# Stacked queries and keys filled from the SBUF buffer of their parts, without the copy in DRAM

**Profile.** How to read it: one execution, slowest core, us unless ns; L and a number is a source line. 1 busy time by engine, 2 the same in 40 slices (tenths; PEclk the granted TensorE clock), 3 DMA queues, 4 the chain that set the end, 5 groups by cost and what they waited for, 6 DMA issues and landing times.

```text
span 1929.0 us, 30803 instructions
## 1 busy us (share of the span) xinstructions
PE 1692.5 (88%) x10360; PEld 673.6 (35%) x10360; DVE 1624.6 (84%) x2819; ACT 1171.0 (61%) x2115; POOL 553.9 (29%) x406
## 2 busy tenths in 40 slices
PE   3567679868899998999899998999899989998997
PEld 1124224422253334433343334333443335322222
DVE  7998898999999899998999899998999686264561
ACT  5011234435755686658655776668655876798885
POOL 1000145322432153304431253304340343154000
PEclk9878789978999999999999999999999999999979
DMA  8443632363227422662227322752145122410210
GB/s 310 134 143 105 186 110 77 117 182 112 91 76 235 137 77 67 183 189 68 83 92 229 112 88 66 213 166 87 55 151 159 37 66 71 110 45 18 77 32 24
DMA packets 164667, 220.89 MB, mean 115 GB/s; under 512 B 11360, under 2 KB 111200, under 8 KB 164512
## 3 DMA queue, kind: packets, MB, share of 16 engines
q1 hardware_dynamic: 163360, 214.74, 36.5%
q10 hardware_dynamic: 1152, 4.19, 0.6%
HBM read 177.61 MB, written 41.16 MB: 113 GB/s over the span
## 4 chain that ended last, share of the span: by engine, by line
PE 52%; DVE 12%; issue 7%; ACT 7%; POOL 2%; DMA 0%; DVEq 0%; SPq 0%; ACTq 0%; POOLq 0%
PE psX L1615 9%; PE psX L1589 9%; PE psX L1590 8%; PE psX L1490 6%; DVE ring L1221 4%; PE psX L1597 4%; PE psX L1545 4%; ACT psX L1104 4%; PE psX L1569 3%; DVE psX L1411 2%; PE psX L1553 2%; ACT pair L1128 2%; PE psX L1628 2%; PE psX L1560 1%; POOL U L974 1%
## 5 line engine op out<-in xcount | busy, mean ns | idle before, releaser
L1128 ACT ACTIVATE pair<-psX 128x512 f32<-128x512 f32 x1024 | 543.8, 601 | 232.6 <-PE psX L1590 229.8
L1221 DVE SCALAR_TENSOR_TENSOR ring<-rho,cj,edges 128x1024 f32<-128x1024 f32 x448 | 601.3, 1386 | 13.7 <-DMA edges<-edge_d 5.6
L964 POOL TENSOR_SCALAR pair<-pair 128x1024 f32<-128x1024 f32 x256 | 309.3, 1217 | 690.3 <-ACT pair L1128 689.5
L1590 PE MATMUL psX<-absent,identb 128*128 128x512 fp8e4 x1024 | 393.5, 384 | 0.0
L1411 DVE CUSTOM_DVE_ANT_0 psX<-psX,absrow 128x1024 f32<-128x1024 f32 x256 | 310.6, 1231 | 88.4 <-PE psX L1569 88.2
L1104 ACT ACTIVATE psX<-psX,mcol 128x1024 f32<-128x1024 f32 x256 | 279.2, 1091 | 100.2 <-DVE mcol L1411 98.5
L1490 PE MATMUL psX<-ring,vp 128*32 128x512 f32 x2048 | 278.9, 659 | 58.9 <-DVE ring L1221 54.8
L1589 PE MATMUL psX<-qs,ks 96*128 96x512 f16 (+1 forms) x768 | 298.0, 388 | 24.4 <-ACT psX L1104 11.1
L1615 PE MATMUL psX<-pair,vals 128*32 128x512 f32 x2048 | 277.2, 607 | 3.8 <-ACT pair L1128 2.1
L974 POOL TENSOR_TENSOR U<-U,chunk 128x512 f32<-128x512 f32 x112 | 179.3, 1601 | 163.0 <-DVE chunk L1439 161.5
L1597 PE MATMUL psX<-pair,ones 128*32 128x512 f32 x1024 | 144.1, 620 | 38.4 <-POOL pair L964 19.7
(11 more groups left out here) (152 smaller groups left out, 1785.3 us busy)
## 6 DMA issues: line engine op xcount, KB each, us to landing
edges<-edge_d SPq DMA_DIRECT2D x112, 512.0 KB, 3.3
rho<-rows_d SPq DMA_DIRECT2D x64, 512.0 KB, 5.7
absrow<-absent_d SPq DMA_DIRECT2D x64, 256.0 KB, 2.6
xb<-xs_d SPq DMA_DIRECT2D x32, 512.0 KB, 5.1
parts_d<-hilo SPq DMA_DIRECT2D x32, 512.0 KB, 3.1
xs_d<-xb SPq DMA_DIRECT2D x24, 512.0 KB, 3.2
ks<-parts_d SPq DMA_DIRECT2D x36, 256.0 KB, 5.8
present<-present_d SPq DMA_DIRECT2D x64, 128.0 KB, 2.1
```

What stands on the lines that cost most here:

```text
L964: nc.gpsimd.tensor_scalar(tile, tile, math.exp(CLIP), math.exp(-CLIP), ALU.min, ALU.max).then_inc(s_clip, 1)
L1128: nc.scalar.activation(pair[:, 2 * (m % 2) + h // 2, (h % 2) * HALF:(h % 2 + 1) * HALF], slot(use), ACT.Exp)\
L1221: nc.vector.scalar_tensor_tensor(g_buf(stage), rho_buf(("rho", b, h)), cj[:, b % 2, jt, h:h + 1], edge, ALU.max, ALU.mult).then_inc(s_mul, 1)
L1590: mm(o, identb[:, :], absent[:, jt, cols], start=False, stop=True).then_inc(s_xw, 1)
```

**Old kernel.**

| what | value |
|---|---|
| time, median of 3 runs | 1931.45 us (1929.66 to 1932.43) |
| the profiled execution, its own time | 1931.07 us |
| its span in the profile | 1929.0 us |
| TensorE busy | 1692.5 us, 88% |
| VectorE busy | 1624.6 us, 84% |
| ScalarE busy | 1171.0 us, 61% |
| store of the parts, xcount, KB each, us to landing | x32, 512.0 KB, 3.1 |
| loads of stacked keys of 256 KB (`ks`) | x36, 5.8 us to landing |
| moved by DMA | 220.89 MB, mean 115 GB/s |
| TensorE waiting for VectorE's tiles of layer 0 (`ring`, L1221) | 54.8 us |
| TensorE waiting for stacked keys | 5.2 us in 2 waits |

**Computes.**

```
def _L2_gnn_ref(x, adj_matrix, Wq, bq, Wk, bk, Wv, bv, Wo, bo, gamma, beta):
    q = (x @ Wq.T + bq).reshape(B, N, H, Dh).transpose(0, 2, 1, 3)     # H = 4, Dh = 32
    k, v = ...                                                         # likewise
    scores = einsum(q, k) / sqrt(Dh), clipped to -10..10, then -10 where adj == 0
    attn = softmax(scores within each chunk of 128 keys)
    out = (attn @ v summed over the chunks) @ Wo.T + bo + x, then a layer norm

def _L3_gnn_ref(x, adj, wq, bq, wk, bk, wv, bv, wo, bo):
    scores = jnp.where(adj == 0, -inf, einsum(q, k) / sqrt(HD))        # HD = 32
    out = (softmax(scores) @ v) @ wo.T + bo

x = _layernorm(x + _L0_gnn_ref(...))
x = _layernorm(x + _L1_gnn_ref(...))
x = _layernorm(x + _L2_gnn_ref(...))
x = _layernorm(x + _L3_gnn_ref(...))
```

**Change tried.** The copy in DRAM (`parts_d`) and its stage `part` are gone. Each stacking now takes 12 DMAs, one for each head and part, straight from `hilo` to its 32 rows, where it took 3. The semaphores are renamed and count 192 for a stacking. ScalarE writes `hi` of a projection only when the stackings of the one before it have landed, the second half of the layer-3 queries among them; before, it waited for the store of the parts. The plan has new durations (stack 4.3 instead of 1.4 us of issue, 3.6 instead of 3.8 us to landing) and four new offsets.

```diff
-TWO_AT = 432.85
+TWO_AT = 432.96
-TILE_STEP = 2.88
-L1_STEP = 2.59
+TILE_STEP = 2.93
+L1_STEP = 2.98
-LAST_AHEAD = 94.93
+LAST_AHEAD = 102.36
...
-            step(t1 + 3.0, ("part", layer, b, i), ("lo", layer, b, i), when(b, "sc", layer, b - 1, 0, 0))
             if layer == 2:
-                step(t1 + 3.0, ("stack", 2, b, i), ("part", 2, b, i), *operands_free(2, b, 2 * NT))
+                step(t1 + 3.0, ("stack", 2, b, i), ("lo", 2, b, i), *operands_free(2, b, 2 * NT))
...
-                elif name == "part":
-                    l, b, m = key
-                    sp.wait_ge(*freed((("q", "k")[m], l, b)))
-                    if b:
-                        sp.wait_ge(*filled(("sc", l, b - 1, 0, 0)))
-                    sp.dma_start(parts_d[l - 2, m, :, :, :, :].rearrange("c h d n -> (h d) c n"), hilo[:, m, :, :])\
-                        .then_inc(s_part[m], 16)
...
-                    sp.wait_ge(s_part[m], 16 * parts[l, b])
+                    sp.wait_ge(*freed((("q", "k")[m], l, b)))
                     dst = operand(m, l, b)
-                    for r, part in enumerate(((0, 0, 1), (0, 1, 0))[m]):
-                        sp.dma_start(dst[r * HD:(r + 1) * HD, :, cols],
-                                     parts_d[l - 2, m, part, :, :, cols].rearrange("h d n -> d h n")).then_inc(done, 16)
+                    for h in range(4):
+                        for r, part in enumerate(((0, 0, 1), (0, 1, 0))[m]):
+                            sp.dma_start(dst[r * HD:(r + 1) * HD, h, cols], hilo[h * HD:(h + 1) * HD, m, part, cols]).then_inc(done, 16)
...
                     if seq.parts_before(l, b):
-                        act.wait_ge(s_part[m], 16 * parts[seq.parts_before(l, b)])
+                        l0, b0 = seq.parts_before(l, b)
+                        for done in [s_stack2[m]] if l0 == 2 else [s_k3] if m else s_q3:
+                            act.wait_ge(done, STACKED * (b0 + 1))
```

More of the change, by code:

```diff
@@ L32 @@
 ROWS = 3 * HD
+STACKED = 16 * 3 * 4
 EXP_LN_SET = 6
@@ L61 @@
     "pool": dict(clip=1.15, ad=1.35, res=2.35),
-    "sp": dict(gx=0.5, rowd=0.5, rho=0.5, edge=0.5, adjn=0.5, absd=0.5, abl=0.5, ld=0.5, st=0.5, part=0.5, stack=1.4, stack2=1.4, prst=0.5, prl=0.5, mrd=1.2,
+    "sp": dict(gx=0.5, rowd=0.5, rho=0.5, edge=0.5, adjn=0.5, absd=0.5, abl=0.5, ld=0.5, st=0.5, stack=4.3, stack2=4.3, prst=0.5, prl=0.5, mrd=1.2,
                eds=0.5, loads=3.0),
@@ L65 @@
 TAIL = {"pe": 0.18, "act": 0.11, "dve": 0.09, "pool": 0.05, "sp": 0.0}
-LANDING = dict(adjt=8.0, eds=3.5, loads=6.0, gx=4.0, rowd=2.5, rho=5.5, edge=4.0, adjn=4.0, absd=3.0, abl=3.0, ld=4.5, st=3.5, part=5.5, stack=3.8, stack2=3.5, prst=3.0, prl=2.6, mrd=2.5)
+LANDING = dict(adjt=8.0, eds=3.5, loads=6.0, gx=4.0, rowd=2.5, rho=5.5, edge=4.0, adjn=4.0, absd=3.0, abl=3.0, ld=4.5, st=3.5, stack=3.6, stack2=3.6, prst=3.0, prl=2.6, mrd=2.5)
 def width(stage):
@@ L248, in project @@
             use(t1, (m, layer, b), ("lo", layer, b, i), x)
-            step(t1 + 1.0, ("hi", layer, b, i), (m, layer, b), when(older, "part", *(older or ()), i), when(not older, "mul", 0, 1, NT - 1, 3),
+            step(t1 + 1.0, ("hi", layer, b, i), (m, layer, b), when(older, "stack", *(older or ()), i),
+                 ("stack2", *older) if older and older[0] == 3 and not i else None, when(not older, "mul", 0, 1, NT - 1, 3),
                  when(not older, "eds", NT - 1))
             step(t1 + 2.0, ("lo", layer, b, i), ("hi", layer, b, i))
-            step(t1 + 3.0, ("part", layer, b, i), ("lo", layer, b, i), when(b, "sc", layer, b - 1, 0, 0))
             if layer == 2:
-                step(t1 + 3.0, ("stack", 2, b, i), ("part", 2, b, i), *operands_free(2, b, 2 * NT))
+                step(t1 + 3.0, ("stack", 2, b, i), ("lo", 2, b, i), *operands_free(2, b, 2 * NT))
             elif i:
-                step(t1 + 3.0, ("stack", 3, b, 1), ("part", 3, b, 1), *operands_free(3, b - 1, 2 * NT))
+                step(t1 + 3.0, ("stack", 3, b, 1), ("lo", 3, b, 1), *operands_free(3, b - 1, 2 * NT))
             else:
-                step(t1 + 3.0, ("stack", 3, b, 0), ("part", 3, b, 0), *queries_free(b, NT))
-                step(t1 + 30.0, ("stack2", 3, b), ("part", 3, b, 0), *queries_free(b, 2 * NT))
+                step(t1 + 3.0, ("stack", 3, b, 0), ("lo", 3, b, 0), *queries_free(b, NT))
+                step(t1 + 30.0, ("stack2", 3, b), ("lo", 3, b, 0), *queries_free(b, 2 * NT))
         use(t + 12.0, ("v", layer, b), ("vb", layer, b), x)
@@ L537, in build @@
     sums_use = {s: i + 1 for i, s in enumerate(s for s in order["pe"] if s[0] in ("gmm", "l1mm"))}
-    parts = {s: i + 1 for i, s in enumerate(seq.stacks)}
     edge_no = {s: i for i, s in enumerate(seq.edges)}
@@ L571, in build @@
         rows_d = scratch("rows_d", [2, 8, N])
-        parts_d = scratch("parts_d", [2, 2, 2, 4, HD, N], F16)
         absent = sb("absent", [P, NT, N], F8)
@@ L680, in build @@
         s_hi = sem("hi_ready")
-        s_part = [sem("q_parts_stored"), sem("k_parts_stored")]
-        s_stack = sem("stacked2")
+        s_stack2 = [sem("queries_stacked2"), sem("keys_stacked2")]
         s_k3 = sem("keys_stacked3")
@@ L900, in _ @@
                     sp.dma_start(nodes(out if s == 3 else xs_d, b), xb[i][:, :, :]).then_inc(s_st[i], 16)
-                elif name == "part":
-                    l, b, m = key
-                    sp.wait_ge(*freed((("q", "k")[m], l, b)))
-                    if b:
-                        sp.wait_ge(*filled(("sc", l, b - 1, 0, 0)))
-                    sp.dma_start(parts_d[l - 2, m, :, :, :, :].rearrange("c h d n -> (h d) c n"), hilo[:, m, :, :])\
-                        .then_inc(s_part[m], 16)
                 elif name in ("stack", "stack2"):
                     l, b, m = (*key, 0)[:3]
-                    units, cols, done = 2 * NT, slice(0, N), s_stack
+                    units, cols, done = 2 * NT, slice(0, N), s_stack2[m]
                     if l == 3 and m:
@@ L1564, in _ @@
                     if it == 0:
-                        pe.wait_ge(s_k3, 48 * (b + 1))
+                        pe.wait_ge(s_k3, STACKED * (b + 1))
                     if it in (0, NT // 2):
-                        pe.wait_ge(s_q3[2 * it // NT], 48 * (b + 1))
+                        pe.wait_ge(s_q3[2 * it // NT], STACKED * (b + 1))
                     for c in range(2):
@@ L1582, in _ @@
                         if l == 2:
-                            pe.wait_ge(s_stack, 96 * (b + 1))
+                            for done in s_stack2:
+                                pe.wait_ge(done, STACKED * (b + 1))
                         else:
-                            pe.wait_ge(s_k3, 48 * (b + 1))
+                            pe.wait_ge(s_k3, STACKED * (b + 1))
                             for half_in in range(2):
-                                pe.wait_ge(s_q3[half_in], 48 * (b + 1))
+                                pe.wait_ge(s_q3[half_in], STACKED * (b + 1))
                             pe.wait_ge(s_mr, 32 * (b + 1))
```

**Effect.** Run time went up by 1.3%.

The kernel after takes 1958.41 us (median of 4, 1956.4 to 1961.56) where the kernel before takes 1931.94 us (4 runs, 1929.66 to 1934.65): a ratio of 1.0134 with a 95% interval of 1.0116 to 1.0152, 26.5 us slower. The profiled execution took 1956.4 us, its span is 1954.3 us.

The account below looks back on a forecast made before the run. It took VectorE to bound the stretch at the first stacking, and VectorE and ScalarE to be filled by the last maxima. The sum was 1931.45 - 4.4 (first stacking) - 2 (end) = 1925 us, range 1917 to 1935.

Parts of the forecast that it names:

- The change acts only at the first and the last stacking, where nothing covers it: Middle batches: TensorE and VectorE share the load and stacked operands are ready long before use, so no effect was claimed there.
- strongest way to the other side: Seven batches: bursts up to 10 us delay edge and row loads, 1.5 us lost each, about 1937 us; slower overall 0.21.
- Twelve issues cost about 5 us, 328 more at 0.42 us hold the queue 138 us: SyncE's queue: each stacking costs 3.8 us more than three issues' 1.26 us; all added issues hold it 138 us longer.
- VectorE gets back 4.4 us at the first stacking: First stacking: 9 us between store and stack fall away, some 5 us remain after issues, VectorE's 4.4 us edge wait ends.
- At the end, 24 issues take back nearly all that is gained, and earlier maxima give 2 us: Last stacking: 24 issues last 10 us from 1804.5 us; maxima move up to 7 us earlier, of which 2 us count.
- The new offsets can move the time some us either way: Every batch: the new offsets reorder the stages, which can move the time some us in either direction.
- Bytes saved in DRAM are worth nothing: Whole kernel: the DRAM bytes saved by the change were given no worth in the forecast time.

**Why the prediction was wrong.**

It forecast 1925 us (1917 to 1935), faster by 4.4 us at the first stacking and 2 us at the end. The kernel took 1958.41 us, 26.5 us slower than before. The main cause is the time for which SyncE's queue is held by the issues: a stacking (the filling of one operand of queries or keys) is 12 DMAs of 0.591 us, 7.5 us in a row, where it was 3 of 0.432 us, and the edge loads that stand behind it in the same in-order queue reach VectorE late. With the 112 edge loads alone moved to ScalarE's queue, and nothing else changed, the kernel took 1930.87 us and VectorE's waits for edges fell from 38.4 to 6.3 us. With 360 small stores that no stage waits for added to the kernel before, it took 58.4 us more.

- **The change acts only at the first and the last stacking, where nothing covers it.** This is the step that failed. It looked only at who waits for the stacked operands. But the change also holds the queue that feeds VectorE, and in the middle VectorE has two edge buffers and little to spare (93% busy between 600 and 800 us in the trace before). And the operands were not always early either: near 400 us TensorE waited 11.6 us for keys that went out as the last of 24 issues, where it had waited 0.6 us. The first output store was 11.4 us late, the sixth 19.2 us. The prediction named the late edge loads as its strongest way to the other side, with 1.5 us lost in each of seven batches, about 1937 us. That size fits the stretch from the first output to the sixth, some 1.6 us for each. What it missed is the 11.4 us lost before the first output, where it kept a gain of 4.4 us, and the 5.0 us lost at the end. In the order of before, 150 to 220 us more of issues cost 0.38 to 0.39 us for each us (58.4 us with the idle stores, 58.2 us with twelve loads from DRAM for three, 82.8 us with this data movement).
- **Twelve issues cost about 5 us, 328 more at 0.42 us hold the queue 138 us.** Too small. The price was taken from three loads out of DRAM that took 1.26 us, 0.42 us each. With 64 KB loads out of DRAM that price held, 0.421 us; from SBUF to SBUF it was 0.591 us, and the queue was held 220 us longer, not 138.
- **VectorE gets back 4.4 us at the first stacking.** It did not. The 9 us between store and load fell away, and the two bursts of 8.11 and 7.47 us took their place; the edge load behind them went out 1.3 us later than before, and VectorE waited 5.0 us.
- **At the end, 24 issues take back nearly all that is gained, and earlier maxima give 2 us.** The issues took more than all: the last keys and first queries held the queue from 1823.1 to 1839.0 us, 16 us instead of 10, and TensorE waited 3.9 us for the keys. The maxima began 21.2 us after the last projection's first part was written, where it had been 18.1 us, so they came later and not earlier, and the span lost another 5.0 us behind that projection.
- **The new offsets can move the time some us either way.** Right in kind. In the kernel before they alone made it 11.9 us faster (1922.79 us). With the old offsets and the old assumed durations, so in the old order, the new data movement took 2017.48 us. So the new order hid much of the damage; how much of that is due to the offsets and how much to the durations was not separated.
- **Bytes saved in DRAM are worth nothing.** Nothing in the runs speaks against it, but none separates the bytes: 16.7 MB fewer moved, and the time went up.

A better assumed duration in the plan did not help (1961.24 us with 7.5 us for a stacking): the waits for edges fell to 15.0 us, and TensorE's waits for other engines grew. So this plan, with its offsets left as they were, found no free place for the issues, while another queue had one. How the 26.5 us divide between the late edges, the late keys and the new places of the stages is not settled, since the order changes with every constant. Nor does the price of 0.38 to 0.39 us hold in every order: measured from the kernel before with the new offsets, the same 220 us of the queue cost the kernel after, whose plan also assumes longer issues, about 37 us, 0.17 us for each.

The Trainium skill, "DMA: Bandwidth & Descriptors", section "Issuing engines are not separate DMA queues", says that starting DMAs on several engines saves only the time to initiate them, "which is usually small relative to the DMA itself". The trace agrees that it is small: 0.33 us for an edge load that lands after 3.4 us. But moving 112 of them to another queue was worth 31 us, because there they no longer stood behind bursts of issues of 0.591 us. The Trainium skill, "Perfetto Trace Analysis", section "DMA Optimizations", says that where the DMA engines are mostly idle, splitting transfers may finish the task sooner. In the trace before the DMA engines were at most 50% busy in 29 of 39 stretches of 50 us, and splitting three loads into twelve made that kernel 58.2 us slower: here the measurement decides against it, for a queue that also carries the stream of a nearly full engine.

**What to carry to other kernels.**

Count issues on a shared in-order queue as work of an engine: multiply their number by their own measured duration, and ask first which loads stand behind them, not only who waits for them. When a transfer is rearranged so that it saves bytes but needs four times the DMAs, put the stream that feeds the nearly full engine on another queue before judging it. When a change comes with new constants of a plan, run the constants alone and the movement alone: here they were worth 12 us one way and 83 us the other, and the two together 26.5 us and not the 71 us of their difference, so the parts do not simply add up.

**What the runs showed of the hardware.**

- An issue from SBUF to SBUF took 0.591 us (median of 480, 64 or 32 KB each). The same pieces out of DRAM took 0.421 us, 16 KB stores from SBUF to DRAM 0.421 us, 512 KB stores of 128 partitions 0.364 us and 512 KB edge loads 0.332 us. Loads of 256 or 128 KB out of DRAM, three to a stacking, took 0.432 us. So neither the bytes nor reading SBUF alone sets the duration of an issue.
- The 64 KB pieces for the keys landed 2.0 us after issue from SBUF and 2.2 us from DRAM (medians), so the source made little difference to a piece of the same size.
- ScalarE's queue took the edge loads at 0.326 us each, 37 us in all, on an engine that is 61% busy, and the kernel became faster by 31 us. The busy share does not count these issues.
- Issues of small DMAs cost time although nothing waits for them: 360 stores of 16 KB made the kernel before 58.4 us slower, while the edge loads behind them still landed 3.4 us after their own issue (3.3 before).
